# Moving 24 weight-quantization chunks from the end of the first layer norm into the first tile of the feed-forward pass (attention block plus int8-quantized FFN, 8 cores of Trainium2)

## The chip, the cores and the metric

One Trainium2 chip, all 8 NeuronCores. Each core works on one of the 8 batch entries by itself, with no exchange. The metric is the device time of one execution in microseconds (us), that of the slowest core. The kernel is written against the engines directly: TensorE (PE), VectorE (DVE), ScalarE (ACT), GpSimd (POOL), SyncE (SP), each with its own instruction stream, in order, joined by semaphores.

## What is computed

One transformer layer, with the layer norm after each residual sum, per batch entry with x of 2048 x 1024:

```python
x = _layernorm(x + attn(x))          # latent attention, 16 heads, causal, scores clipped to +-80
x = _layernorm(x + ffn(x))

def fake_quant_weight(w, bits=8):    # per tensor
    qmax = 2.0 ** (bits - 1) - 1
    scale = jnp.max(jnp.abs(w)) / qmax
    return jnp.clip(jnp.round(w / scale), -qmax - 1, qmax) * scale

def qat_lora_linear(x, W, b, A, B):
    base = x @ fake_quant_weight(W).T + b
    return base + 2.0 * ((x @ A.T) @ B.T)      # rank 16

h   = gelu(qat_lora_linear(x, W_fc, b_fc, A_fc, B_fc))      # 1024 -> 4096
out = qat_lora_linear(h, W_proj, b_proj, A_proj, B_proj)    # 4096 -> 1024
```

Both weight matrices (4096 x 1024 each) have to be rounded to integers on the chip before their matmuls use them. The scale is multiplied in behind the matmuls.

## The kernel before

Activations lie with the feature on the partitions and the 2048 positions along the free dimension. Phases follow one another: 0 and 1 project the latents, rotary parts and values; 2 is the attention of 16 heads, which also reads both FFN matrices once to find their largest magnitude; 3 normalizes the heads and multiplies by W_O; 4 is the first layer norm; 5 is the FFN with the second layer norm, over 8 tiles (`t`) of 256 positions.

**A quantization chunk** is a 128 x 512 block of one weight matrix. There are 128: first 64 of W_fc (two for each of 32 blocks `oc` of 128 FFN features), then 64 of W_proj (eight for each of 8 output blocks `dc`). `_quant_front` issues its load of 256 KB (L788) into one of three buffers QSG, then two ScalarE passes: L791 scales and adds 0.5, L795 casts to int8 into one of two buffers QTI. `_quant_back` has two VectorE passes: L804 compares the two to correct the rounding, L812 subtracts and writes bf16 into RTF (W_fc) or RTP (W_proj). The load of chunk c waits for the L812 of chunk c - 3. From chunk 32 on, loads go in turn to GpSimd's, ScalarE's and SyncE's queue by c mod 3. ScalarE's and SyncE's streams are in order, so a load on ScalarE's queue is issued only when ScalarE has reached it, and stands directly ahead of the L791 of its own chunk.

`emit_quant_chunk` writes one step into the streams: the back of the oldest chunk if two are under way, then the front of the next. Who calls it sets where the chunks lie: phase 3 makes 32 calls (one behind each W_O group), phase 4 makes 16 (two behind each of 8 slices), and the 24 calls at the end of phase 4 follow the last layer norm pass (L1032, L1039). Phase 5 then makes the backs of what is still under way, loads and casts the ten pieces of B_fc and B_proj (L1072, L1075: the loads use the same three QSG buffers, and each waits for the user of the buffer two or three places before), makes the rank-16 products UO (L1092), and begins the tiles.

A tile is: 32 blocks `oc`, each 8 matmuls XT x RTF and one UO x BSF into one of two halves of PSUM, then a gelu on ScalarE (L1120, into HH), which frees the half; in tile 0 two calls of `emit_quant_chunk` follow each block's gelu while there are chunks, and a `while` loop behind block 31 makes what is left. Then 32 matmuls HH x APT into a 16-row result, which VectorE scales into UPt (L1137); the first projection group waits for UPt. Then 8 projection groups `dc` of 32 matmuls HH x RTP and one UPt x BSP, evacuated by ScalarE (L1151) and VectorE (L1157), then the sums, statistics and the second layer norm, and the output.

```python
for oc in range(32):
    ...
    if self.quant_sched or self.q_inflight:
        self.emit_quant_chunk()
        self.emit_quant_chunk()
while self.quant_sched or self.q_inflight:
    self.emit_quant_chunk()
```

Of the kernel before, what the change touches and what calls it, by code (L numbers as in the profile page):

```python
# [167 lines left out]
class Builder:  # L168
# [778 lines left out]
    def phase4(self):  # L947
# [98 lines left out]
            self.xt_rdy[dslice] = apl[(3, dslice)]  # L1046
        self.ph4_bar = [self.xt_rdy[7], rt, sq_last, self.absmax_last]
        self.q_rtp_free = list(self.xt_rdy.values()) + [self.wo_done]
        for _ in range(24):
            self.emit_quant_chunk()  # L1050

    def phase5(self):
        P = self.P
# [251 lines left out]
```

How the kernel before makes its waits and increments, by code:

```python
    @staticmethod  # L41
    def _waits(e, waits):
        best = {}
        for sem, val in waits:
            k = id(sem)
            if k not in best or best[k][1] < val:
                best[k] = (sem, val)
        for sem, val in best.values():
            e.wait_ge(sem, val)
# [7 lines left out]
        def emit(e, fn=fn, w=w, ch=ch, n0=n0):  # L57
            Prog._waits(e, w)
            if n0:
                e.wait_ge(ch, n0)
            fn(e).then_inc(ch, 1)
# [18 lines left out]
            def emit(e, fn=fn, w=w, ch=ch):  # L80
                Prog._waits(e, w)
                fn(e).then_inc(ch, 1)
# [27 lines left out]
        def emit(e, fn=fn, w=w, sem=sem):  # L110
            Prog._waits(e, w)
            fn(e).then_inc(sem, 16)
```

## Time and profile before

| | us |
|---|---|
| median of the two runs shown (2199.25 and 2245.24) | 2222.25 |
| the profiled execution | 2201.22 |
| span of its slowest core, core 0, from first to last instruction | 2199.6 |
| spans of the 8 cores | 2187.0 to 2199.6 |

Of the span, TensorE matmuls are busy for 1342.0 us (61%), VectorE for 1017.9 us (46%), ScalarE for 881.8 us (40%), GpSimd for 74.0 us (3%). Attention ends at about 890 us, the W_O product and first layer norm at 1238 us, and the first FFN tile with its chunks at 1540 us; the other seven tiles take the rest.

How to read the rows below: times are us from the start of the span, on core 0. In a timeline row stand the start, the time it lasted (for several merged instructions from the first start to the last end), the engine, the line of the kernel, the operation, what it writes and reads, how many, and in brackets how long the engine had been idle before and what ended that. ACTq, SPq and POOL rows with DMA are the issue of a load, not the load itself. PEclk is the clock granted to TensorE as a share of 2.4 GHz.

### The profile page before, as it was taken

How to read it: one execution, taken by the hardware profiler on the slowest of the kernel's cores; microseconds unless marked ns; L12 is line 12 of the kernel's file. 1: busy time of each engine (PE TensorE's matmuls, PEld its weight loads, DVE VectorE, ACT ScalarE, POOL GpSimd, SP SyncE). 2: the span in 40 equal slices, each digit the busy share in tenths (PEclk: the TensorE clock that was granted, in tenths of full speed). 3: DMA queues.
4: the chain of work that ended last, by engine and by line, in shares of the span. 5: the costliest groups of instructions: out<-in, count | busy, mean ns of one | idle time of the engine just before them, and what ended most of it. 6: DMA issues, size and time to landing. Idle time of an engine off the chain costs nothing.

```text
span 2199.6 us, 28229 instructions; the slowest of 8 cores (2187.0 to 2199.6 us)
## 1 busy us (share of the span) xinstructions
PE 1342.0 (61%) x7027; PEld 679.3 (31%) x7038; DVE 1017.9 (46%) x1317; ACT 881.8 (40%) x1229; POOL 74.0 (3%) x119
## 2 busy tenths in 40 slices
PE   1073666666677676354442104437989879898895
PEld 0020122222222222021110002225657556575663
DVE  2247677777777778644446644551120111201112
ACT  0000366666666666123461235662332423324231
POOL 0000000000000000000000000000000000000000
PEclk9585887887878878567655555558989889898997
DMA  6410012112221223222220122320000000000000
GB/s 187 132 38 0 10 60 66 51 59 68 66 62 47 65 66 137 100 58 82 62 72 0 44 83 77 98 85 1 20 20 1 20 1 20 20 1 20 1 21 20
DMA packets 50749, 112.28 MB, mean 51 GB/s; under 512 B 12528, under 2 KB 23280, under 8 KB 48288
## 3 DMA queue, kind: packets, MB, share of 16 engines
q0 software_dynamic: 13552, 50.08, 7.1%
q1 hardware_dynamic: 28688, 41.26, 6.2%
q10 hardware_dynamic: 8352, 19.14, 2.9%
q8 instruction: 64, 1.05, 0.2%
q14 instruction: 93, 0.76, 0.1%
HBM read 97.47 MB, written 8.39 MB: 48 GB/s over the span
## 4 chain that ended last, share of the span: by engine, by line
PE 39%; DVE 24%; ACT 16%; DMA 11%; issue 8%; DVEq 1%; ACTq 1%; SPq 0%; POOLq 0%
PE PSD L313 32%; DVE CL L681 6%; ACT PT L688 4%; ACT QSG L791 3%; DVE MXW L554 3%; PE BIG L597 3%; DMA QSG<-wPRr 3%; DMA QSG<-wFCr 3%; DVE CL L674 3%; PE PSD L665 2%; ACT QTI L795 2%; DMA STG<-xT 1%; ACT TSQ L1172 1%; DVE XT L1039 1%; DVE XFM L1032 1%
## 5 line engine op out<-in xcount | busy, mean ns | idle before, releaser
L688 ACT ACTIVATE PT<-CL 128x1024 bf16<-128x1024 f16 (+1 forms) x320 | 310.8, 971 | 184.0 <-DVE CL L674 98.1
L313 PE MATMUL PSD<-XT,RTF 128*128 128x256 bf16 x2048 | 304.5, 298 | 99.6 <-ACT HH L1120 97.5
L681 DVE TENSOR_SCALAR CL<-PSD 128x1024 f16<-128x1024 f32 x192 | 235.2, 1225 | 73.3 <-PE BIG L597 30.8
L665 PE MATMUL PSD<-QH,KH 96*128 96x512 bf16 (+3 forms) x640 | 197.7, 401 | 111.4 <-DVE CL L674 49.9
L313 PEld LDWEIGHTS PSD<-XT,RTF 128*128 128x128 bf16 x2048 | 194.5, 105 | 171.7 <-issue 116.6
L313 PE MATMUL PSD<-HH,RTP 128*128 128x256 bf16 x2048 | 234.6, 273 | 6.4 <-DVE UPt L1137 6.4
L597 PE MATMUL BIG<-PT,VP 128*65 128x512 bf16 (+3 forms) x640 | 197.1, 396 | 67.4 <-ACT PT L688 54.5
L313 PEld LDWEIGHTS PSD<-HH,RTP 128*128 128x128 bf16 x2048 | 195.3, 98 | 36.9 <-issue 8.5
L1120 ACT ACTIVATE HH<-PSD,BFCS,SML 128x256 bf16<-128x256 f32 x256 | 144.3, 564 | 143.4 <-PE PSD L313 127.9
L791 ACT ACTIVATE QSG<-QSG,SML 128x512 f32<-128x512 f32 x128 | 104.0, 813 | 178.2 <-DMA QSG<-wFCr 61.0
L674 DVE SCALAR_TENSOR_TENSOR CL<-PSD,TRI 128x896 f16<-128x896 f32 (+1 forms) x128 | 122.7, 959 | 45.2 <-PE BIG L597 22.1
L1151 ACT ACTIVATE PTMP<-PSD,BPRS,SML 128x256 f32<-128x256 f32 x64 | 36.1, 563 | 253.6 <-PE PSD L313 253.6
L1157 DVE TENSOR_TENSOR Y2C<-PTMP,XT 128x256 bf16<-128x256 f32 x64 | 27.2, 426 | 229.7 <-ACT PTMP L1151 229.7
L597 PEld LDWEIGHTS BIG<-PT,VP 128*65 128x65 bf16 x640 | 75.8, 121 | 180.8 <-issue 155.9
L804 DVE TENSOR_TENSOR QSG<-QSG,QTI 128x512 f32<-128x512 f32 x128 | 88.6, 692 | 90.8 <-ACT QTI L795 81.7
L795 ACT CAST QTI<-QSG 128x512 int8<-128x512 f32 x128 | 79.1, 618 | 121.1 <-DVE RTF L812 110.4
L665 PEld LDWEIGHTS PSD<-QH,KH 96*128 96x128 bf16 x640 | 52.4, 102 | 235.1 <-issue 219.6
L313 PE MATMUL PSD<-XA,WOBs 128*128 128x512 bf16 x250 | 73.5, 462 | 72.2 <-ACT WOBs L917 68.9
L1137 DVE TENSOR_SCALAR UPt<-PSD,SML 16x256 bf16<-16x256 f32 x8 | 3.8, 472 | 236.7 <-PE PSD L313 236.7
L499 ACT ACT_TABLE_LOAD x1 | 1.3, 1283 | 250.5 <-DVE VP L469 250.5
L313 PE MATMUL PSD<-XA,WDQ 128*128 128x512 bf16 x63 | 18.7, 468 | 110.3 <-DVE CQ L385 62.8
L554 DVE TENSOR_REDUCE MXW<-STG 128x1 f32<-128x1024 f32 x64 | 78.1, 1220 | 7.0 <-DVE MXW L554 0.5
(148 smaller groups left out, 1330.7 us busy)
## 6 DMA issues: line engine op xcount, KB each, us to landing
STG<-wFCr POOLq DMA_DIRECT2D x32, 512.0 KB, 4.4
STG<-wPRr POOLq DMA_DIRECT2D x32, 512.0 KB, 4.5
STG<-xT SPq DMA_DIRECT2D x8, 1024.0 KB, 6.3
out<-OST SPq DMA_DIRECT2D x64, 128.0 KB, 1.9
QSG<-wFCr POOLq DMA_DIRECT2D x27, 256.0 KB, 2.9
QSG<-wFCr ACTq DMA_DIRECT2D x26, 256.0 KB, 2.7
QSG<-wPRr ACTq DMA_DIRECT2D x22, 256.0 KB, 2.7
QSG<-wPRr SPq DMA_DIRECT2D x22, 256.0 KB, 3.0
```

The lines of the kernel that those rows point to most:

```text
L313: e.matmul(outap, la, ra, start=st, stop=sp),
L554: rd = P.v(lambda e, ci=ci, sl=sl: e.tensor_reduce(self.MXW[:, ci:ci + 1], sl, AXX, ALU.max, apply_absolute_value=True), waits=[self.ax_ld ...
L597: qb=qb, kt=kt: e.matmul(self.BIG[0:65, lq:lq + qext], self.VP[:, pcol:pcol + 65], self.PTB[cs][:, off:off + qext], start=(kt == 0), stop= ...
L665: e.matmul(self.PSD[pslot][:, 512 * half: 512 * half + qext], self.KHB[b][0:96, 128 * kt:128 * kt + 128], self.QHB[b][0:96, qlo:qlo + qext ...
L674: e.scalar_tensor_tensor(self.CLB[cs][:, 0:qw], self.PSD[pslot][:, 0:qw], -80.0, self.TRI[:, 0:qw], ALU.max, ALU.min),
L681: e.tensor_scalar(self.CLB[cs][:, 0:qw], self.PSD[pslot][:, 0:qw], 80.0, -80.0, ALU.min, ALU.max),
L688: etok = P.s(lambda e, cs=cs, qw=qw: e.activation(self.PTB[cs][:, 0:qw], self.CLB[cs][:, 0:qw], AF.Exp, scale=ISQ), waits=[ctok, self.pv_t ...
L791: p1 = P.s(lambda e, qsg=qsg, smoff=smoff: e.activation(qsg[:, 0:512], qsg[:, 0:512], AF.Identity, bias=self.SML[:, 6:7], scale=self.SML[: ...
L795: p2 = P.s(lambda e, qsg=qsg, qti=qti: e.copy(qti[:, 0:512], qsg[:, 0:512]), waits=[p1, self.q_prev.get(("p4", c - 2))])
L804: p3 = P.v(lambda e, qsg=qsg, qti=qti: e.tensor_tensor(qsg[:, 0:512], qsg[:, 0:512], qti[:, 0:512], ALU.is_lt), waits=[self.q_prev[("p2", ...
L1120: hh_tok[oc] = P.s(lambda e, oc=oc, sl=sl: e.activation(self.HH[:, TC * oc:TC * oc + TC], self.PSB[sl][:, 0:TC], AF.Gelu, bias=self.BFCS[: ...
L1151: pa = P.s(lambda e, dc=dc, sl=sl, ph=ph: e.activation(self.PTMP[:, TC * ph:TC * ph + TC], self.PSB[sl][:, 0:TC], AF.Identity, bias=self.B ...
```

## The change

The loop of 24 calls at the end of phase 4 is taken out. Nothing else changes.

```diff
         self.ph4_bar = [self.xt_rdy[7], rt, sq_last, self.absmax_last]
         self.q_rtp_free = list(self.xt_rdy.values()) + [self.wo_done]
-        for _ in range(24):
-            self.emit_quant_chunk()
 
     def phase5(self):
```

Since every chunk that hasn't been made is made in tile 0 of phase 5, the 24 chunks (16 of W_fc, 8 of W_proj) are now made there: before, 56 chunks lay in tile 0, two behind each of blocks 0 to 27; now there are 80, two behind each of blocks 0 to 31 and 16 more in the `while` loop. Lines behind the edit have numbers lower by two.

VectorE behind the last layer norm pass. QSG_95 to QSG_97 are the three load buffers, QTI_98 and QTI_99 the two integer buffers, BSF and BSP the bias-side matrices, UO the rank-16 product. These rows of the difference begin with the last chunk that phase 4 leaves under way:

```order
 L804 TENSOR_TENSOR QSG_97<-QSG_97,QTI_99 128x512
 L812 TENSOR_TENSOR RTF<-QTI_99,QSG_97 128x8x64
+L1073 CAST BSF<-QSG_95 16x512
+L1073 CAST BSF<-QSG_96 16x512
+L1073 CAST BSF<-QSG_97 16x512
+L1073 CAST BSF<-QSG_95 16x512
+L1073 CAST BSF<-QSG_96 16x512
+L1073 CAST BSF<-QSG_97 16x512
+L1073 CAST BSF<-QSG_95 16x512
+L1073 CAST BSF<-QSG_96 16x512
+L1073 CAST BSP<-QSG_97 16x512
+L1073 CAST BSP<-QSG_95 16x512
+L1090 TENSOR_SCALAR UO<-PSD,SML 16x512 x4
```

The casts and UO now follow that chunk directly; before, 24 pairs of L804 and L812 stood between.

ScalarE in the kernel before, from the last chunks to the projection. HH rows are the gelus of blocks 27 and 28 to 31, PTMP rows evacuate the projection groups:

```order
L1120 ACTIVATE HH<-PSD,BFCS,SML 128x256
L788 DMA QSG_96<-wPRr 128x512
L791 ACTIVATE QSG_96<-QSG_96,SML 128x512
L795 CAST QTI_98<-QSG_96 128x512
L791 ACTIVATE QSG_97<-QSG_97,SML 128x512
L795 CAST QTI_99<-QSG_97 128x512
L1120 ACTIVATE HH<-PSD,BFCS,SML 128x256 x4
L1151 ACTIVATE PTMP<-PSD,BPRS,SML 128x256 x8
```

ScalarE in the changed kernel, from the gelu of block 31 on:

```order
L1118 ACTIVATE HH<-PSD,BFCS,SML 128x256
L791 ACTIVATE QSG_95<-QSG_95,SML 128x512
L795 CAST QTI_98<-QSG_95 128x512
L788 DMA QSG_96<-wPRr 128x512
L791 ACTIVATE QSG_96<-QSG_96,SML 128x512
L795 CAST QTI_99<-QSG_96 128x512
L791 ACTIVATE QSG_97<-QSG_97,SML 128x512
L795 CAST QTI_98<-QSG_97 128x512
```

The four gelus in a row are gone: a pair of chunks follows each gelu, and behind the last one stand 18 chunks (the two of its block and the 16 of the `while` loop) before the first PTMP. A load on ScalarE's own queue (L788) stands ahead of each third chunk, as before. On VectorE the same 16 chunks now stand between the end of the blocks and UPt. SyncE's, ScalarE's and GpSimd's queues each keep the number of their chunk loads; on SyncE the bias loads now stand three W_proj and five W_fc loads earlier.

## Rows read from the trace of the kernel before

**Rows 1.** The page: span, TensorE in 40 slices, its granted clock.
```profile
span 2199.6 us, 28229 instructions; the slowest of 8 cores (2187.0 to 2199.6 us)
...
PE   1073666666677676354442104437989879898895
...
PEclk9585887887878878567655555558989889898997
```

**Rows 2.** Windows: start:end, length, busy us of each engine, clock, DMA, GB/s.
```profile
1238.00:1300.40 62.40, 6.30 (x16) 1.95 (x16) 34.70 (x51) 33.51 (x47) 3.76 (x7) 0.53 0.34 98
1327.00:1482.70 155.70, 60.29 (x252) 31.41 (x252) 75.99 (x110) 95.91 (x141) 9.14 (x17) 0.52 0.30 92
1482.70:1495.20 12.50, 10.03 (x50) 5.97 (x50) 2.06 (x4) 2.25 (x4) 0.00 (x0) 0.59 0.00 1
1495.20:1525.70 30.50, 30.46 (x264) 25.14 (x264) 2.98 (x7) 3.94 (x7) 0.00 (x0) 1.00 0.01 1
```

**Rows 3.** Timeline of ScalarE in the 24 chunks behind the layer norm.
```profile
1252.04 0.81 ACT L791 ACTIVATE QSG<-QSG,SML 128x512 f32<-128x512 f32 x1 [3.29 <-DMA QSG<-wFCr]
...
1281.31 0.81 ACT L791 ACTIVATE QSG<-QSG,SML 128x512 f32<-128x512 f32 x1 [2.31 <-DMA QSG<-wPRr]
...
1289.30 0.81 ACT L791 ACTIVATE QSG<-QSG,SML 128x512 f32<-128x512 f32 x1 [2.42 <-DMA QSG<-wPRr]
...
1290.91 0.81 ACT L791 ACTIVATE QSG<-QSG,SML 128x512 f32<-128x512 f32 x1
...
1293.82 0.34 ACTq L788 DMA_DIRECT2D QSG<-wPRr  x1
...
1296.66 0.81 ACT L791 ACTIVATE QSG<-QSG,SML 128x512 f32<-128x512 f32 x1 [2.35 <-DMA QSG<-wPRr]
```

**Rows 4.** Timeline of tile 0: gelus of blocks 0 and 28, and the end.
```profile
1327.04 0.56 ACT L1120 ACTIVATE HH<-PSD,BFCS,SML 128x256 bf16<-128x256 f32 x1
...
1482.74 1.22 ACT L1120 ACTIVATE HH<-PSD,BFCS,SML 128x256 bf16<-128x256 f32 x2
...
1484.00 0.69 DVE L812 TENSOR_TENSOR RTP<-QTI,QSG 128x512 bf16<-128x512 int8 x1 [0.31 <-DVE QSG L804]
...
1488.75 5.70 PE L313 MATMUL PSD<-HH,APT 128*16 128x256 bf16 x32 [0.97 <-ACT HH L1120]
...
1494.62 0.47 DVE L1137 TENSOR_SCALAR UPt<-PSD,SML 16x256 bf16<-16x256 f32 x1 [9.93 <-PE PSD L313]
...
1495.24 3.65 PE L313 MATMUL PSD<-HH,RTP 128*128 128x256 bf16 x32 [0.80 <-DVE UPt L1137]
```

**Rows 5.** Waits from 1327 to 1482.7 us: total us, times, longest.
```profile
PE PSD L313 <- ACT HH L1120: 92.5, 28, 5.2
...
ACT QSG L791 <- DMA QSG<-wPRr: 46.2, 18, 3.6
```

**Rows 6.** Timeline of VectorE and SyncE around the 24 chunks.
```profile
1239.18 0.69 DVE L812 TENSOR_TENSOR RTF<-QTI,QSG 128x512 bf16<-128x512 int8 x1 [0.31 <-DVE QSG L804]
...
1299.70 0.69 DVE L812 TENSOR_TENSOR RTP<-QTI,QSG 128x512 bf16<-128x512 int8 x1 [0.66 <-DVE QSG L804]
...
1300.57 0.33 SPq L1072 DMA_DIRECT2D QSG<-bFCbT  x1
...
1302.56 0.41 DVE L1075 CAST BSF<-QSG 16x512 bf16<-16x512 f32 x1 [0.37 <-DMA QSG<-bFCbT]
```

**Rows 7.** Windows of 1 us around the rise of the clock.
```profile
1491.00:1492.00 1.00, 1.00 (x7) 0.65 (x5) 0.00 (x0) 0.00 (x0) 0.00 (x0) 0.50 0.00 0
1492.00:1493.00 1.00, 1.00 (x7) 0.62 (x6) 0.00 (x0) 0.00 (x0) 0.00 (x0) 0.52 0.00 0
1493.00:1494.00 1.00, 1.00 (x11) 0.83 (x10) 0.00 (x0) 0.00 (x0) 0.00 (x0) 1.00 0.00 0
```

**Rows 8.** ScalarE's table loads, 1320 to 1490 us.
```profile
L1120 ACT ACT_TABLE_LOAD x1 | 1.3, 1283 | 26.0 <-PE PSD L313 26.0
```

## Prediction

> **What bounds the kernel now.** I read the page first, then the windows around the lines that the diff touches, then the timeline of each engine there, and last the waits. The page gives a span of 2199.6 us and a granted TensorE clock of 5 to 7 tenths in slices 17 to 27 of 40, that is up to 1485 us [rows 1]. The profiled execution took 2201.22 us, so 1.6 us lie outside the span. The median of the two runs shown is 2222.25 us, 1.0% above it (2199.25 and 2245.24 us); everything below is worked out against the 2201.22 us.
>
> The windows show three stretches [rows 2]. From 1238.0 to 1300.4 us (the 24 chunks that the diff removes from this place, after two that were already under way) TensorE does only the 16 early UO matmuls, 6.3 us, while ScalarE is busy for 33.5 us and VectorE for 34.7 us of 62.4: nobody is full, so it is a chain. From 1327.0 to 1482.7 us, the first 28 of the 32 blocks (oc) of the first time tile, TensorE is busy for 60 us of 156, ScalarE for 96, VectorE for 76. From 1482.7 to 1495.2 us, where no chunk is left, TensorE is busy for 10 us of 12.5.
>
> What the chain is can be read from ScalarE's own order [rows 3]. Two ScalarE passes make one chunk, and where nothing is waited for a chunk follows the last after 1290.91 - 1289.30 = 1.61 us. But each third chunk has its load on ScalarE's own queue, directly in front of the pass that needs it: issued at 1293.82, first used at 1296.66. So three chunks take 1296.66 - 1289.30 = 7.36 us, and over the 18 chunks from 1252.04 to 1296.66 the mean is 44.62 / 18 = 2.48 us a chunk. Inside the blocks the same chain runs with one gelu (HH) for every two chunks: (1482.74 - 1327.04) / 28 = 5.56 us a block [rows 4]. The waits agree: TensorE waited 92.5 us for HH in 28 pieces, and ScalarE waited 46.2 us in 18 pieces for loads of wPRr [rows 5]. So in both stretches it is the chain of chunks that sets the end, and the matmuls of the first tile are already hidden behind it.
>
> **The change part by part.** All 128 chunks are still made, and every one in the same way. Only the place of 24 of them moves. The 56 chunks that filled blocks 0 to 27 become 80; each block takes two, so 64 go into blocks 0 to 31 and the last 16 follow without any HH, ahead of UPt on VectorE, which the first projection group waits for.
>
> - Removed ahead of the bias casts: the first bias load on SyncE is issued 0.18 us after the VectorE step of the last chunk but one (1299.70 + 0.69 = 1300.39, issue 1300.57). In the changed kernel that step is the one at 1239.18 to 1239.87, so the load goes at 1240.05: **-60.5 us** [rows 6]. All that follows (ten bias loads and casts, UO, the gelu table, HH of block 0) depends on nothing else and moves with it, HH of block 0 from 1327.04 to 1266.5.
> - Added in blocks 28 to 31: eight chunks. Four blocks at 5.56 us: **+22.2 us** [rows 4].
> - Added behind block 31: 16 chunks at 2.48 us: **+39.7 us** [rows 3]. The row ends for this price are 1.61 us a chunk (ScalarE never waiting) and (1289.30 - 1281.31) / 3 = 2.66 us (the slowest three). I take the mean over 18, because five of the sixteen again have their load on ScalarE's queue, the same share of one in three.
> - The end of the pass: before, from the next free place on ScalarE (1482.74) to the first projection matmul (1495.24) it is 12.5 us: four blocks without chunks, the APT matmuls from 1488.75, UPt. In the changed kernel all of this but UPt lies beside the 16 chunks. What is left is the last chunk's VectorE steps, 1484.00 + 0.69 - 1482.74 = 1.95 us, 0.1 us of gap, and the 0.62 us from UPt to the projection: 2.7 us [rows 4]. **-9.8 us.**
> - The clock: before, the projection starts with TensorE in full run at 1.00. In the changed kernel HH of block 31 would be at 1266.5 + 31 x 5.56 = 1438.9 and the APT matmuls done by about 1448, so TensorE has stood for some 39 us when the projection begins. The run that begins at 1488.75 is granted 0.50 up to between 1492 and 1493 and 1.00 from 1493 on, that is 1.2 and then 2.4 GHz [rows 4, 7]; some 4.2 us at half speed, of which half is lost: **+2.1 us** (from 0, if the clock stayed up, to the rival below).
> - The bias loads on SyncE and the three load queues: the removed chunks carried loads on SyncE, ScalarE and GpSimd; each queue keeps their number and their order, and buffers take turns as before. Nothing: SyncE has no work of its own here. If a load came late, the mean of 2.48 us would already hold it.
>
> Sum: -60.5 + 22.2 + 39.7 - 9.8 + 2.1 = **-6.3 us**, which gives 2201.2 - 6.3 = 2194.9 us, -0.3%. The gain is no hidden chunk; it is the end of the pass that goes behind chunks. With the chunk prices at their row ends (24 chunks at 1.61 us: 38.6 instead of 61.9, so -23; or at 2.66: +2) the sum runs from -29.6 to -4.4 if all 24 change their price, and from -20.2 to -3.4 if only the sixteen do.
>
> Four more blocks now have gelu and Identity in turn on ScalarE. The stretch from 1320 to 1490 us has one table load, 1.3 us, for 28 such turns [rows 8], so I cost this at nothing. The Trainium skill, ScalarE: Activation LUTs, section "Table sets: the hidden batching unit", tells one to batch activations by table set and not to mix them; taken alone that speaks against the change, and at the 1.28 us of the row, two loads for each of four blocks would be +10.3 us and the sum +4.0. The trace disagrees with that reading, and the same section says why: Identity and copy stand in every set.
>
> **The rivals.**
>
> Rival A, all hidden: the blocks absorb the chunks. In that pass TensorE is idle for over 90 us and ScalarE for 60, while the 24 chunks are only the 33.5 us of ScalarE work of the removed stretch, so on busy shares they would fit [rows 2, 5]. Then the -60.5 stand alone: 2201.2 - 60.5 = 2140.7 us. Against it: each block takes two chunks by the code, and the idle time of ScalarE is the wait for its own loads. The Trainium skill, Perfetto Trace Analysis, section "Optimization Strategy", says that stages with different limits may gain by being interleaved. By that rule this rival would hold; the trace speaks against it, since the stage that it goes into has the chunk chain as its limit already.
>
> Rival B, the tail runs free: without HH between them the 16 chunks run at 1.61 us. 16 x 0.87 = 13.9 us less: 2181 us. Against it: the removed stretch had no HH either and took 2.48 us.
>
> Rival C, slower than before: TensorE's clock does not come back at the start of the projection. For it: through the blocks, at a busy share of 39%, the clock stood at 0.52, and the changed kernel holds TensorE still for longest just ahead of its densest work. The eight projection groups take 30.5 us at full clock [rows 2]; at half they take 30.5 more, 28.4 more than my term: 2223.3 us. It decides from 16.9 us at half clock on, where half of that eats up the other terms' -8.4. Against it: the unbroken run at 1488.75 had it back within 4.2 us [rows 7].
>
> Rival D, nothing at all: the end of the pass isn't hidden, because HH of the last blocks stays late or APT waits. Then -9.8 goes and the sum is +3.5: 2204.7 us. Against it: HH of block 31 is ahead of all 16 chunks on ScalarE, and UPt alone is behind them.
>
> **How the numbers follow.** My forecast 0.76, A 0.04, B 0.07, C 0.05, D 0.08. The forecast's own range is 2172 to 2198 us, from the two ends of the chunk price (-29.6 and -3.4). A measurement of this kernel can tell about 2% from no change, that is 44 us here: only A is faster than that, and slower than that would need C with a run like the slower of the two shown. So faster 0.04, within 0.93, slower 0.03. The range takes in B and the lowest chunk price (2172) at the low side and at the high side D, C (2223) and the slower of the runs shown less my 6 us (2239): 2172 to 2239.
>
> **What would show it right or wrong.** Right: the first bias cast at about 1242 instead of 1302.6; HH of block 0 at about 1266.5; then 32 blocks at 5.56 us; 16 chunks of 2.48 us to about 1484; the APT matmuls done some 35 us before UPt; UPt at about 1486 and the first projection matmul at about 1487 instead of 1495.2, with a granted clock of 0.50 for about 4 us. Wrong: blocks much under 5.5 us (A), chunks of 1.6 us behind block 31 (B), a projection of 60 us (C), or APT matmuls directly ahead of UPt (D).

## The result and the profile after

The changed kernel takes 2193.29 us (median of 43 runs, 2189.84 to 2235.32) where the kernel before takes 2198.91 us (median of 42 runs, 2194.33 to 2245.24). The ratio is 0.9962 with a 95% interval of 0.9946 to 0.9977, that is 5 to 12 us less, a small gain that is clear of noise. The forecast was 2194.9 us, 6.3 us less. Some executions of any kernel here are a few per cent longer on one die; the medians are of all runs and the ratios of the others, so that the ratio is worth 8.4 us where the medians lie 5.6 us apart. (With 42 runs the median of before is 23 us under that of the two runs shown first; the profiled execution of 2201.22 us was the better guide.)

The page of the changed kernel, its first lines and the slices that answer to [rows 1]:

```profile
span 2187.5 us, 28229 instructions; the slowest of 8 cores (2174.5 to 2187.5 us)
...
PE   1072766767666776354442243317989879898795
...
PEclk9585987887978878577755555558989889898997
```

The span is 12 us shorter on this execution. Nothing else on the page tells where: busy times and instruction counts are the same. The windows around tile 0 do; these rows stand against [rows 2], for the changed kernel: from the end of the layer norm to the gelu of block 0, blocks 0 to 31, from the gelu of block 31 to UPt, and the projection.

```profile
1233.90:1262.30 28.40, 14.47 (x50) 5.35 (x50) 9.88 (x18) 1.28 (x1) 0.54 (x1) 0.66 0.12 32
1262.30:1431.60 169.30, 64.60 (x270) 33.34 (x270) 84.30 (x122) 106.27 (x155) 10.78 (x20) 0.51 0.31 95
1431.60:1478.40 46.80, 6.28 (x32) 3.90 (x32) 26.51 (x40) 26.34 (x37) 2.69 (x5) 0.54 0.32 96
1478.40:1511.00 32.60, 32.01 (x265) 25.92 (x265) 3.42 (x8) 3.95 (x7) 0.00 (x0) 0.94 0.00 1
```

The third row is the new idle stretch of TensorE: 46.8 us with 6.3 us of matmuls. The timeline of the changed kernel at its two ends, against [rows 4, 6]:

```profile
1235.00 0.69 DVE L812 TENSOR_TENSOR RTF<-QTI,QSG 128x512 bf16<-128x512 int8 x1 [0.31 <-DVE QSG L804]
...
1237.85 0.41 DVE L1073 CAST BSF<-QSG 16x512 bf16<-16x512 f32 x1 [0.37 <-PE PSD L313]
...
1262.31 0.56 ACT L1118 ACTIVATE HH<-PSD,BFCS,SML 128x256 bf16<-128x256 f32 x1
...
1431.61 0.56 ACT L1118 ACTIVATE HH<-PSD,BFCS,SML 128x256 bf16<-128x256 f32 x1
...
1432.32 6.28 PE L313 MATMUL PSD<-HH,APT 128*16 128x256 bf16 x32 [7.84 <-ACT HH L1118]
...
1477.58 0.69 DVE L812 TENSOR_TENSOR RTP<-QTI,QSG 128x512 bf16<-128x512 int8 x1 [0.31 <-DVE QSG L804]
1478.38 0.47 DVE L1135 TENSOR_SCALAR UPt<-PSD,SML 16x256 bf16<-16x256 f32 x1
1478.99 5.16 PE L313 MATMUL PSD<-HH,RTP 128*128 128x256 bf16 x32 [40.39 <-DVE UPt L1135]
```

The APT matmuls end at 1438.6, and UPt, which needs nothing but them, starts at 1478.38, directly behind the last chunk's L812: it waits in VectorE's order. The projection starts after 40.39 us of idle time, and its first group takes 5.16 us instead of 3.65.

One profile of one core carries noise from attention (here the layer norm ended 4 us sooner for no reason of the change), so for every kernel I took the same five stretches from the timelines of all eight cores, each from the start of one instruction to the start of another, and give the median over the cores in us. "LN" is the last pass of the layer norm, "gelu 0" and "gelu 31" HH of blocks 0 and 31, "second group" the start of the second projection group, "sums" the first matmul of the second norm's sums.

| | LN to gelu 0 | gelu 0 to gelu 31 | gelu 31 to UPt | UPt to second group | second group to sums | LN to sums |
|---|---|---|---|---|---|---|
| before | 88.95 | 159.69 | 6.30 | 4.42 | 26.7 | 286.2 |
| changed | 29.05 | 169.59 | 46.66 | 6.36 | 26.7 | 278.5 |
| difference | -59.9 | +9.9 | +40.4 | +1.9 | 0 | -7.7 |

### The profile page after: what moved, and what is told of

Its sections match the earlier page's. It is cut to its first block, busy times and chain, and to the rows that moved or that the text cites. A ratio compares the mean times of both kernels' runs of the same rounds, so it can differ in the third digit from the quotient of the medians.

```text
span 2187.5 us, 28229 instructions; the slowest of 8 cores (2174.5 to 2187.5 us)
## 1 busy us (share of the span) xinstructions
PE 1342.4 (61%) x7027; PEld 682.1 (31%) x7038; DVE 1017.9 (47%) x1317; ACT 882.8 (40%) x1229; POOL 74.2 (3%) x119
## 4 chain that ended last, share of the span: by engine, by line
PE 39%; DVE 25%; ACT 17%; DMA 10%; issue 8%; DVEq 1%; ACTq 1%; SPq 0%; POOLq 0%
PE PSD L313 32%; DVE CL L681 6%; ACT PT L688 5%; ACT QSG L791 3%; DVE MXW L554 3%; PE BIG L597 3%; DVE CL L674 3%; DMA QSG<-wFCr 3%; PE PSD L665 2%; DMA QSG<-wPRr 2%; ACT QTI L795 2%; DMA STG<-xT 1%; ACT TSQ L1170 1%; DVE XT L1039 1%; DVE RB L885 1%
## 5 line engine op out<-in xcount | busy, mean ns | idle before, releaser
L597 PE MATMUL BIG<-PT,VP 128*65 128x512 bf16 (+3 forms) x640 | 198.9, 398 | 67.4 <-ACT PT L688 54.7
L791 ACT ACTIVATE QSG<-QSG,SML 128x512 f32<-128x512 f32 x128 | 104.2, 814 | 171.8 <-DMA QSG<-wFCr 64.7
L804 DVE TENSOR_TENSOR QSG<-QSG,QTI 128x512 f32<-128x512 f32 x128 | 88.6, 692 | 87.9 <-ACT QTI L795 79.3
L313 PE MATMUL PSD<-XA,WOBs 128*128 128x512 bf16 x250 | 72.5, 457 | 72.2 <-ACT WOBs L917 68.9
```

What stands on the lines that cost most here:

```text
L313: e.matmul(outap, la, ra, start=st, stop=sp),
L597: qb=qb, kt=kt: e.matmul(self.BIG[0:65, lq:lq + qext], self.VP[:, pcol:pcol + 65], self.PTB[cs][:, off:off + qext], start=(kt == 0), stop= ...
L791: p1 = P.s(lambda e, qsg=qsg, smoff=smoff: e.activation(qsg[:, 0:512], qsg[:, 0:512], AF.Identity, bias=self.SML[:, 6:7], scale=self.SML[: ...
L804: p3 = P.v(lambda e, qsg=qsg, qti=qti: e.tensor_tensor(qsg[:, 0:512], qsg[:, 0:512], qti[:, 0:512], ALU.is_lt), waits=[self.q_prev[("p2", ...
```

## The experiments

Every run was timed in five rounds beside the kernel before. Times and ratios with their 95% intervals:

| run | edit | median us | ratio to before | LN to sums |
|---|---|---|---|---|
| changed | | 2193.3 | 0.9962 (0.9946 to 0.9977) | 278.5 |
| e1_keep16 | 16 of 24 calls stay | 2194.1 | 0.9949 (0.9914 to 0.9984) | 276.7 |
| e5_front24 | 24 ahead of block 0 | 2199.9 | 0.9984 (0.9943 to 1.0025) | 280.1 |
| e10_front16 | 16 ahead of block 0 | 2189.4 | 0.9970 (0.9947 to 0.9993) | 275.6 |
| e9_warm | dummy matmuls before UPt | 2192.1 | 0.9987 (0.9961 to 1.0013) | 278.7 |
| e4_in_proj | 16 between projection groups | 2194.0 | 0.9969 (0.9932 to 1.0005) | 278.9 |
| e2_q_off_act | no load on ScalarE's queue | 2167.6 | 0.9847 (0.9792 to 0.9903) | 248.1 |
| e6_q4buf | e2 and a fourth buffer | 2124.5 | 0.9654 (0.9637 to 0.9670) | 212.9 |
| e7_before_q4buf | e6 without the change | 2133.6 | 0.9689 (0.9672 to 0.9706) | 218.0 |
| e11_front16_q4 | e6, 16 ahead of block 0 | 2121.3 | 0.9670 (0.9635 to 0.9705) | 207.9 |
| e12_q4_in_proj | e6, 16 in the projection | 2122.6 | 0.9658 (0.9646 to 0.9670) | 212.9 |
| e13_q4_front8_proj | e6, 8 ahead, 8 in the projection | 2123.4 | 0.9639 (0.9611 to 0.9668) | 202.4 |

Where two runs differ by less than their intervals, the stretches have to decide. They come from one execution on eight cores; from LN to the sums the cores of the changed kernel lie between 276.7 and 281.1 us, those of the kernel before between 283.4 and 288.3.

### Keep 16 of the 24 calls (e1_keep16)

```diff
+        for _ in range(16):
+            self.emit_quant_chunk()
```

These two lines stand at the end of phase 4, in the place of the 24 calls.

> 16 of the 24 calls stay behind the layer norm, so exactly 64 chunks lie in blocks 0 to 31 of tile 0 and none behind block 31. My theory (the gain is the end of the pass, 9.8 us of last gelus and APT matmuls that go beside chunks; each chunk costs about 2.5 us wherever it stands): -20.2 for eight chunks fewer behind the layer norm, +22 for four blocks with chunks, -9.8 for the end, nothing for the clock since TensorE hardly stands still: about -8 us against the kernel before, as much as the full change. Rival (each chunk taken from behind the layer norm gains its own share, 8.4/24 = 0.35 us): a third of the gain, -2.8 us. Reading: UPt about 8 us behind the gelu of block 31.

Measured 0.9949, and 276.7 us from LN to the sums, 9.4 less than before. Two thirds of the removed calls are back, and the gain is whole; a gain of its own for each chunk would have left 2.8 us. The timeline around the end of the pass:

```profile
1469.11 0.56 ACT L1120 ACTIVATE HH<-PSD,BFCS,SML 128x256 bf16<-128x256 f32 x1
1469.82 6.29 PE L313 MATMUL PSD<-HH,APT 128*16 128x256 bf16 x32 [9.31 <-ACT HH L1120]
1477.14 0.47 DVE L1137 TENSOR_SCALAR UPt<-PSD,SML 16x256 bf16<-16x256 f32 x1
1477.76 3.65 PE L313 MATMUL PSD<-HH,RTP 128*128 128x256 bf16 x32 [1.65 <-DVE UPt L1137]
```

UPt comes 8.0 us behind the gelu of block 31. From gelu 0 to UPt the run takes 169.36 + 8.32 = 177.7 us against 166.0 before: four more blocks with chunks, at 169.36 / 31 = 5.46 us each 21.9 us, have come for 11.7 us. So 10.2 us of the end are hidden, where 9.8 were worked out. The run also prices the chunks at both places without any model. Kept behind the layer norm, the 16 cost 67.19 - 29.05 = 38.1 us; behind block 31 they cost 46.66 - 8.32 = 38.3 us. They are equal, so these 16 moves gain nothing, and lose the clock term of some 1.9 us (the section on the clock below).

### All 24 ahead of block 0 (e5_front24), and 16 (e10_front16)

```diff
+        for _ in range(24):
+            self.emit_quant_chunk()
         for t in range(NTC):
```

> The 24 chunks are made neither behind the layer norm nor behind the blocks, but in a row ahead of block 0 of tile 0, behind the bias casts; 56 chunks then lie in blocks 0 to 27 as in the kernel before. My theory: the end of the pass is exposed again as before (12.5 us from the gelu of block 28 to the projection), so the gain is gone: 0 to +3 us against the kernel before. Rival (what helps is that the bias loads and UO no longer stand behind 24 chunks): the gain of the full change stays, about -8 us.

Measured 0.9984, too wide to tell 0 from -8 us. The stretches tell it: from gelu 0 to UPt 159.67 + 5.86 = 165.5 us, as before (166.0). The end is exposed again, as my theory had it:

```profile
1471.16 1.22 ACT L1120 ACTIVATE HH<-PSD,BFCS,SML 128x256 bf16<-128x256 f32 x2
...
1477.16 5.41 PE L313 MATMUL PSD<-HH,APT 128*16 128x256 bf16 x32 [0.97 <-ACT HH L1120]
1482.76 0.47 DVE L1137 TENSOR_SCALAR UPt<-PSD,SML 16x256 bf16<-16x256 f32 x1 [9.65 <-PE PSD L313]
```

But LN to gelu 0 is 83.77 us and not 88.95, so I missed 5.2 us: at this place the chunks run on beside the UO matmuls and the wait of the first gelu. From LN to the sums it is 6.1 us less than before, not 0 to +3. The two hidden pieces are different ones, so I tried them together, with 16 chunks there and none behind block 31:

> The 16 chunks that the change puts behind block 31 are made ahead of block 0 of tile 0 instead, behind the bias casts; 64 chunks lie in blocks 0 to 31 and none behind. In e5 chunks at that place ran beside the UO matmuls and the table load, and HH of block 0 came 5.9 us sooner after the layer norm than in the kernel before. My theory: that gain and the hidden end of the pass (as in e1) add up: -6 - 10 = about -15 us against the kernel before, ratio 0.993. Rival (the two overlap, or the time is set elsewhere): as e1, 0.9955 or less gain.

Measured 0.9970 and 275.6 us from LN to the sums, 10.6 less than before and 1.1 less than e1. The 16 chunks cost 65.52 - 29.05 = 36.5 us here, 1.7 us less than behind the layer norm. The rival came true: the two gains do not add up to 15 us, and the expected ratio of 0.993 lies outside the interval. The expectation read the 5.2 us of e5 as what the place gives, and with 16 chunks only 1.7 of them are there. Behind the layer norm 24 chunks cost 59.9 / 24 = 2.50 us each and the 16 of e1 only 2.38. The chunks themselves run alike. From LN to the first bias cast it is 64.75 us before, 44.55 us in e1 and 4.69 us in the changed kernel, so 24 chunks take 60.1 us (2.50 each) and 16 take 39.9 us (2.49 each). The difference arises behind them, from the first cast to gelu 0, which takes 24.2 us before, 24.4 us in the changed kernel and 22.6 us in e1. These 1.7 us are half of what is missing; why e1 has them stays open.

### The clock term (e9_warm)

```diff
+            if t == 0:
+                wc = max(c for (k, c) in self.q_prev if k == "p2") - 2
+                self.mmg(self.PSB[4][:, 0:TC],
+                         [(self.RTP[:, 0:128], self.XT16[:, 0:TC])] * 32,
+                         [self.q_prev[("p2", wc)], self.big_free_ln1])
```

> The changed kernel with 32 more matmuls on TensorE whose result nobody reads, released by the third chunk from the end, so that TensorE runs without a gap for some 6 us before UPt. It measures the clock term. My theory: the first projection group, 5.16 us in the changed kernel, takes 3.65 us as in the kernel before, granted clock 1.00 from its start, 1.5 us less than the changed kernel in the profile (too little to be seen in the times). Rival (the 1.5 us are something else, a weight load or a late UPt): 5.16 us as now.

In the changed kernel the first projection group starts in windows of 1 us that read:

```profile
1478.00:1479.00 1.00, 0.01 (x1) 0.04 (x2) 0.74 (x2) 0.00 (x0) 0.00 (x0) 0.50 0.00 0
...
1481.00:1482.00 1.00, 1.00 (x7) 0.69 (x6) 0.00 (x0) 0.00 (x0) 0.00 (x0) 0.50 0.00 0
1482.00:1483.00 1.00, 1.00 (x10) 0.87 (x9) 0.00 (x0) 0.00 (x0) 0.00 (x0) 0.94 0.00 0
1483.00:1484.00 1.00, 1.00 (x11) 0.78 (x8) 0.00 (x0) 0.00 (x0) 0.00 (x0) 1.00 0.00 0
```

That is 1.2 GHz for about 3 us and 2.4 GHz from there. With the dummy matmuls in front the same group has the full clock from its first window, and takes 3.65 us:

```profile
1485.00:1486.00 1.00, 0.87 (x8) 0.81 (x9) 0.00 (x0) 0.00 (x0) 0.00 (x0) 1.00 0.00 0
```
```profile
1477.01 6.55 PE L313 MATMUL PSD<-XT,RTP 128*128 128x256 bf16 x32 [33.13 <-ACT QTI L795]
1485.13 3.65 PE L313 MATMUL PSD<-HH,RTP 128*128 128x256 bf16 x32 [1.57 <-DVE UPt L1140]
```

In the median of the eight cores UPt to the second group is 4.42 us against 6.36. So these 1.9 us (1.5 on the core shown) are the half clock behind the idle stretch. The median hides that only five cores have 4.4 us. On cores 3, 4 and 7 the clock rose beside the dummy matmuls too, but read 0.50 again for some 3 us around the start of the projection, and they have 6.0 to 6.1 us. Core 3:

```profile
1482.00:1483.00 1.00, 0.00 (x0) 0.00 (x0) 0.69 (x2) 0.00 (x0) 0.00 (x0) 1.00 0.00 0
...
1484.00:1485.00 1.00, 1.00 (x7) 0.67 (x6) 0.00 (x0) 0.00 (x0) 0.00 (x0) 0.50 0.00 0
...
1487.00:1488.00 1.00, 1.00 (x11) 0.90 (x10) 0.00 (x0) 0.00 (x0) 0.00 (x0) 1.00 0.00 0
```
```profile
1483.76 5.22 PE L313 MATMUL PSD<-HH,RTP 128*128 128x256 bf16 x32 [2.22 <-DVE UPt L1140]
```

The group's length follows the clock on each core, dummy matmuls or not, which is what the experiment asks; but matmuls in front do not make the full clock sure. In e1, with the APT matmuls close in front, three cores of eight have 5.9 to 6.1 us too. The time of e9 does not show the term (behind the sums four of its cores took 16 us more than in the changed kernel). The Trainium skill, TensorE: Matmul & The Clock Gate, section "Part 1: The HAM clock gate (the "warmup" mystery)", says that the throttled state is the default and that activity releases it. The trace agrees as to the release: on all eight cores of e9 the clock rose to 1.00 before UPt. It does not bear out that a stretch with other matmuls in front then starts at full clock, since on three cores it fell back.

### What sets the price of a chunk (e2_q_off_act, e6_q4buf)

```diff
-                  else (("gpsimd", "dqw"), ("scalar", "dqs"),
-                        ("sync", "dqy"))[c % 3])
+                  else (("gpsimd", "dqw"), ("sync", "dqy"))[c % 2])
```

> The changed kernel, with the loads of chunks 32 and up in turn on GpSimd's and SyncE's queue and none on ScalarE's. My theory (the chain is ScalarE's two passes plus the load that ScalarE issues itself once in three chunks): that wait goes, and the next bound is the ring of three buffers, one load of 2.9 us, 1.5 us of ScalarE and 1.8 us of VectorE and about 0.3 us of gaps, 6.5 us for three chunks or 2.15 us a chunk: blocks of 4.3 us instead of 5.5, the 16 chunks at 2.15 us instead of 2.45: about -42 us against the changed kernel, 2150 us. Rival 1 (the ring of buffers is the bound already, whatever queue loads): no change, 2193 us. Rival 2 (VectorE or ScalarE are the bound once loads are early, 1.8 us a chunk): blocks of 3.9 us, -62 us, 2131 us.

Measured 0.9847 and 248.1 us, 30.4 less than the changed kernel, where 42 were expected. Blocks take 142.20 / 31 = 4.59 us instead of 5.47, and behind block 31 a chunk follows the last after 2.30 us instead of 2.49 (from the first pass of the first of the 18 chunks to that of the last, over 17). So ScalarE's own load was in the chain. The next bound came nearer to the 2.15 us that I had worked out for the ring than to 1.8. ScalarE's waits for these loads, from gelu 0 to the last chunk (total us, times, longest), have changed from few long ones to many short ones, changed kernel first, then e2:

```profile
ACT QSG L791 <- DMA QSG<-wPRr: 47.6, 22, 3.7
```
```profile
ACT QSG L790 <- DMA QSG<-wPRr: 26.4, 36, 1.6
```

The sum for the blocks was too low by 0.3 us (4.59 against 4.3). The gelus are not the reason, since two chunks without a gelu take 2 x 2.30 = 4.6 us as well: a turn of the ring takes 6.9 us and not the 6.5 that I had added up, and which link is longer I have not followed. To test the ring, a fourth buffer on memory that is idle here:

```diff
+        self.QSG.append(self.PTMP)
...
+        if c == 40:
+            self.q_ring += list(range(3, 4))
+        qb = self.q_ring.pop(0)
+        self.q_ring.append(qb)
+        qsg = self.QSG[qb]
```

These are the main lines; the ten bias loads take their buffers from the same ring.

> As e2_q_off_act (changed kernel, no chunk load on ScalarE's queue), with a fourth load buffer from chunk 40 on, on the memory of PTMP, which is idle until the projection. The run of e2 showed 4.57 us a block and about 2.3 us a chunk behind block 31. My theory (there the ring of three buffers is the bound): with four buffers VectorE (1.8 us a chunk) or ScalarE (2 x 1.61 + 0.65 = 3.9 us a block) is the next bound: blocks of 3.9 us, the 16 chunks at 1.8 us, 29 us less than e2, ratio to the kernel before about 0.971. Rival (loads share the DMA engines or the queues and get no earlier by a buffer): as e2, 0.985.

Measured 0.9654, 2124.5 us. The two rates came close to what was worked out: 121.54 / 31 = 3.92 us a block (3.9 expected) and 1.88 us a chunk behind block 31 (1.8). From LN to the sums it is 35 us less than e2, where 29 were expected: 20.7 in the blocks, 7.5 behind them, and 6.7 ahead of gelu 0, where the ten bias loads share the buffers, which I had not counted. By the ratios it would be 42 us (0.0193 of 2199), but the six runs of e2 lie between 2157 and 2187 us and their interval leaves some 13 us to either side. Outside the stretch the two traces do not differ (up to LN 1227.4 against 1227.8 us, behind the sums 674.9 against 675.0). The wait for loads is all but gone:

```profile
ACT QSG L801 <- DMA QSG<-wPRr: 4.0, 6, 1.4
```

### The change with a fast chain (e7_before_q4buf)

> The kernel before (24 chunks behind the layer norm), with the queues and the four buffers of e6. It differs from e6 by the change alone, now with a chunk chain that is a quarter faster. My theory: the gain of the change is the exposed end of the pass, which does not depend on the price of a chunk, so e6 is again some 8 us faster than e7 (e7 about 0.975). Rival (the change gains because chunks cost more behind the layer norm than in the pass): with fast chunks the difference goes to zero or turns.

Measured 0.9689 against 0.9654 for e6 in the same rounds: 7.7 us between them (0.0035 of 2198.5), with some 5 us to either side from the two intervals. (The 0.975 was missed because e6 itself came out faster than expected.) The stretches say 218.0 against 212.9, 5.1 us, and the fastest core of e7 (215.5) is slower than the slowest of e6 (214.7). So the gain stays with chunks at 1.9 instead of 2.5 us, and the rival, that it goes to zero or turns, is out. That its size does not depend on the price of a chunk is not shown: by the stretches it is 5.1 us where it was 7.7, and the times cannot tell the two apart. It can be followed by terms here too: ahead of gelu 0 -43.9, to gelu 31 +6.7, to UPt +30.9, clock +1.8. About 0.9 us of what is missing is the end itself, which is shorter here: 10.7 us from the gelu of block 28 to UPt, against 11.6 in the kernel before.

### Chunks between the projection groups (e4_in_proj, e12_q4_in_proj, e13_q4_front8_proj)

```diff
-            while self.quant_sched or self.q_inflight:
-                self.emit_quant_chunk()
...
             for dc in range(8):
+                for _ in range((3, 3, 3, 3, 3, 3)[dc] if t == 0 and dc < 6 else 0):
+                    self.emit_quant_chunk()
```

> The changed kernel, with the 16 chunks behind block 31 emitted three ahead of each of the first six projection groups of tile 0 (they belong to groups 6 and 7) instead of all ahead of UPt. My theory (the 40 us in which TensorE stands behind UPt are a plain wait in VectorE's order and not a need of the projection): six groups then run beside the chunks at 3 x 2.45 + 0.65 = 8.0 us a group, 48 us, then two groups of 3.8 us: about 58 us from UPt's first possible time against 72 us, -14 us against the changed kernel, 2179 us. Rival (the groups' evacuations on ScalarE and VectorE queue behind chunk passes and hold the PSUM halves, so nothing is won): 2190 us or more.

Measured 0.9969, no gain; LN to sums is 278.9 against 278.5 us. My theory fell, in the way of the rival. The idle 40 us ahead of the projection are gone (UPt comes 6.8 us behind gelu 31), and the second group to the sums takes 68.7 us instead of 26.7. One set of three chunks, on ScalarE and VectorE:

```profile
1457.63 0.56 ACT L1150 ACTIVATE PTMP<-PSD,BPRS,SML 128x256 f32<-128x256 f32 x1
1458.29 0.81 ACT L791 ACTIVATE QSG<-QSG,SML 128x512 f32<-128x512 f32 x1
1458.43 0.43 DVE L1156 TENSOR_TENSOR Y2C<-PTMP,XT 128x256 bf16<-128x256 f32 x1 [6.69 <-ACT PTMP L1150]
1458.96 0.69 DVE L804 TENSOR_TENSOR QSG<-QSG,QTI 128x512 f32<-128x512 f32 x1
...
1460.80 0.62 ACT L795 CAST QTI<-QSG 128x512 int8<-128x512 f32 x1 [1.70 <-DVE RTP L812]
1461.27 0.54 POOL L788 DMA_DIRECT2D QSG<-wPRr  x1 [11.97 <-DVE RTP L812]
...
1464.34 0.81 ACT L791 ACTIVATE QSG<-QSG,SML 128x512 f32<-128x512 f32 x1 [2.92 <-DVE RTP L812]
...
1468.63 0.81 ACT L791 ACTIVATE QSG<-QSG,SML 128x512 f32<-128x512 f32 x1 [2.77 <-DMA QSG<-wPRr]
...
1470.24 0.56 ACT L1150 ACTIVATE PTMP<-PSD,BPRS,SML 128x256 f32<-128x256 f32 x1
```

VectorE stood 6.69 us for PTMP, which stands behind three fronts on ScalarE; the backs stand behind that, ScalarE's cast waits 1.70 us for the first of them, GpSimd's load is issued only then, and the next two fronts wait 2.92 and 2.77 us for their loads. (The view puts the first of these waits down to an L812 that ended just before; in the kernel an L791 waits for its load only, here the one issued at 1461.27.) A set takes 1470.24 - 1457.63 = 12.6 us, where the same three chunks in a row take 7.4. With early loads and the fourth buffer (given up from block 30 on):

> e6 with the 16 last chunks three ahead of each of the first six projection groups, as e4 had them; the fourth buffer leaves the ring from block 30 on, since it is PTMP's memory. In e4 a set of three chunks took 12.6 us, because ScalarE's passes waited for the back of a chunk that stood behind the group's evacuation on VectorE, and two loads came late after it. My theory: with no load on ScalarE's queue one of the two late loads goes, and a set takes 7 to 9 us: from the gelu of block 31 to the second norm's sums about 60 us against 69 us in e6, ratio about 0.961. Rival (the lockstep of the two engines stays): 12 us a set or more, no gain or slower than e6, 0.967.

Measured 0.9658, as e6. PTMP rows of this run:

```profile
1393.49 0.56 ACT L1165 ACTIVATE PTMP<-PSD,BPRS,SML 128x256 f32<-128x256 f32 x1
1403.38 0.56 ACT L1165 ACTIVATE PTMP<-PSD,BPRS,SML 128x256 f32<-128x256 f32 x1
1413.49 0.56 ACT L1165 ACTIVATE PTMP<-PSD,BPRS,SML 128x256 f32<-128x256 f32 x1
```

A set takes 10 us, between the 7 to 9 of the theory and the 12 of the rival. The expected 60 us from gelu 31 to the sums became 68 (68.9 in e6): what is won ahead of the groups is given back in them. The last two runs share the chunks out otherwise:

> e6 (four buffers, no load on ScalarE's queue) with 16 chunks ahead of block 0 and none behind block 31. My theory: 16 x 1.8 us less behind block 31 and as much ahead of block 0 less some 2 us that lie beside the UO matmuls, and the projection starts with a warm clock (1.9 us): about 4 us less than e6, ratio to the kernel before 0.9636. Rival (the place of the 16 chunks doesn't matter): as e6, 0.9654.

Measured 0.9670 with an interval from 0.9635 to 0.9705, which tells nothing; by the stretches 207.9 against 212.9 us in e6, -5.0 as expected (-4).

> A mix of the two: eight chunks ahead of block 0, 64 in the blocks, eight one or two at a time ahead of projection groups 0 to 6. My theory: +13 us ahead of block 0, some 48 us from the gelu of block 31 to the sums of the second norm instead of 69 us: 8 us less than e6, ratio 0.9618. Rival (one chunk in a group costs as much as three, because the late load and the evacuation come once in each group): 0.967.

Measured 0.9639 (0.9611 to 0.9668). The stretch from LN to the sums is the shortest of all, 202.4 us, 10.6 less than e6 where 8 were expected. By it e13 is the best version, by its time it can't be told from e6; both beat the two kernels of this study by over 3%.

## Why the prediction was right

By its steps, with the medians over eight cores beside them:

| step | predicted | measured |
|---|---|---|
| removed ahead of the bias casts | -60.5 | -59.9 |
| blocks 28 to 31, 16 chunks behind, end of the pass (22.2 + 39.7 - 9.8) | +52.1 | +50.3 (216.25 - 165.99) |
| clock at the start of the projection | +2.1 | +1.9 |
| sum | -6.3 | -7.7; by the times -8.4 (-5 to -12) |

- That the removal is worth what it takes away and no more: right. All that follows moved by 60 us, and as much less the end came back.
- That both stretches have the chunk chain as their limit: right, and shown by e2 and e6, in which the chain alone was made faster and blocks and chunks followed it from 5.47 to 3.92 and from 2.49 to 1.88 us.
- The price of a chunk: right. 2.48 us was taken, and the chunks behind block 31 follow one another at 2.49 us (by the difference to e1 the 16 cost 38.3 us, 2.40 each). From the gelu of block 28 to UPt the added piece is 63.0 - 11.6 = 51.4 us, where 52.1 were worked out. Of the 1.4 us by which the sum was too small the larger part is not in any term: the first 28 blocks, which the change leaves as they are, took 153.3 us instead of 154.6, a difference that lies within the spread of the cores (151.9 to 155.1 and 153.1 to 155.7). So the sum is good to some 2 us and no better, and that it came within 1.4 is in part luck.
- That the gain is the end of the pass: right, shown by e1 (present with 16 calls back), e5 (gone from the stretch gelu 0 to UPt when the 24 stand in front) and e7 (it stays with a fast chain, though its size there is less sure). Its size: 9.8 us was worked out, e1 shows 10.2.
- The clock term: right, and e9 shows it to be the clock, core by core.
- The table loads, costed at nothing: right. ScalarE has one load of 1.3 us in the pass with 32 turns between gelu and Identity, where the rule to batch by table set (the Trainium skill, ScalarE: Activation LUTs, section "Table sets: the hidden batching unit"), taken alone, gave +10.3 us at the price of the prediction.

ScalarE's groups by line in the changed kernel, 1250 to 1500 us:

```profile
L791 ACT ACTIVATE QSG<-QSG,SML 128x512 f32<-128x512 f32 x80 | 65.1, 814 | 71.2 <-DMA QSG<-wPRr 47.6 <-DMA QSG<-wFCr 13.6 <-DVE RTP L812 5.1
...
L1118 ACT ACT_TABLE_LOAD x1 | 1.3, 1283 | 93.1 <-PE PSD L313 93.1
```

- The rivals: A (all hidden, 2141 us) is out, since the blocks kept their pace and 16 chunks stand bare; so is B (tail at 1.61 us): 2.49 was measured. C (the clock stays down) did not come, since the clock was back 3.1 us into the projection, nor did D (the end isn't hidden), since the APT matmuls were done at 1438.6, 40 us ahead of UPt. What rival A rests on, the advice to interleave stages with different limits (the Trainium skill, Perfetto Trace Analysis, section "Optimization Strategy"), fails here for the reason given: the stage that takes the chunks in has them as its limit already.

What stays open: why the piece from the first bias cast to gelu 0 is 1.7 us shorter in e1, which link makes a turn of the ring 6.9 us in e2, and why the change gains 5.1 us by the stretches with the fast chain and 7.7 with the slow one.

## What to carry to other kernels

Moving work out of a stretch in which other engines idle gains nothing by itself if it goes where the same chain is already the limit; add up the chain's links in both places, and look at what else lies exposed at the ends, since that is all that can be hidden. Look first at what the chain is made of: a load that stands in the in-order stream of the engine that needs it, directly ahead of its user, is paid in full, and another queue and one more buffer (68 us together by the ratios, 66 by the stretches) were worth eight times the move. And two in-order engines that each wait for the other in every group make interleaved work dearer (12.6 us instead of 7.4 for three chunks), so price a set as it will stand in both streams.

## What the runs showed that I had not expected

- The clock came back after 3.1 us (core 0; 3.1 to 6.0 over the eight) of matmuls in the projection of the changed kernel, and after 4.2 us of the APT matmuls in the kernel before (core 0); the rows read 0.50 and then 1.00, with 0.94 in one window between. And it can fall again at once: on three cores of e9 it read 1.00, then 0.50 for some 3 us, then 1.00.
- Chunks in a row ahead of block 0 cost 2.28 us each (54.7 / 24 in e5 and 36.5 / 16 in e10), those behind the layer norm 2.38 to 2.50: the first three run beside the UO product, and the last 15 of e5 follow one another at 2.47 us, as they do elsewhere.
- A fourth buffer of 2 KB a partition gave about as much again as taking the loads off ScalarE's queue: 35 us after 30 by the stretches (42 after 25 by the ratios, 0.9962 to 0.9847 to 0.9654, with some 13 us to either side).
